# Last attention pass of a small vision tower: first half of the final sum closed early, int8 rounding left in float32, residual added in two rounded parts

## The diff under test

- The last pass: the order on TensorE is pairs 0 to 3 of tiles 0, 1; the hi products of pairs 0 to 3 of tiles 2, 3; the last unit of attention; then all that tiles 0, 1 still need; then all that tiles 2, 3 need. `attend(p, 3)` stands one group of 8 matmuls (lo, pairs 0 to 3, tiles 2, 3) and one of 16 (hi, pairs 4, 5) earlier.
- h goes into the banks as two parts in float32r, rounded by ScalarE (`round_h`) and VectorE into space of the weights.
- VectorE makes the factor of tiles 0, 1 between the two pairs of statistics, and rounds those tiles before it makes the factor of tiles 2, 3.
- The second half's int8 values stay in float32 with the magic number on them. VectorE's last subtraction is gone, TensorE transposes float32, and ScalarE takes the magic number off as a bias.
- GpSimd's second `finish` stands behind the low parts of pairs 4 and 5.
- w2 is rounded in four instructions between others; block 3 of `up` stands behind the output sum of pass 1; the first block of each `up` starts before the low parts of its input are there.

Left out of the diff: the new tiles `ident_r`, `unround` and the semaphore `h_split`, and the count that waits for the constants (6 for 5).

```diff
@@ -312,6 +315,11 @@
         for name, _, _ in loads:
             loaded[name] = sem("ld_" + name)
 
+        h_parts = [[wqkv[:, part, k, 0:2 * D] for k in range(D_OUT)] for part in (HI, LO)]
+
+        def h_pair(k):
+            return h[:, HT + 2 * k:HT + 2 * k + 2, :].rearrange("p i d -> p (i d)")
+
         def out_of(slot, i):
 
             return slot[:, i // 2, i % 2 * D:(i % 2 + 1) * D]
@@ -349,13 +357,14 @@
             pool.tensor_copy(identb[:, :], ident[:, :]).then_inc(consts, 1)
             pool.memset(mhalf[:, :], -0.5).then_inc(consts, 1)
             pool.memset(zeros[:, :], 0.0).then_inc(consts, 1)
+            pool.memset(unround[:, :], -MAGIC).then_inc(consts, 1)
 
             pool.memset(pt[:, 0, :, :], 0.0).then_inc(consts, 1)
             pool.memset(pt[:, 1, :, :], 0.0).then_inc(consts, 1)
             pool.wait_ge(loaded["tok_bias"], 16)
             pool.wait_ge(loaded["pos"], 16)
             pool.tensor_tensor(tok_bias[:, :], tok_bias[:, :], pos[:, :], ALU.add).then_inc(tokb_ready, 1)
-            pool.wait_ge(consts, 5)
+            pool.wait_ge(consts, 6)
 
             def power(k, half, first=0, last=HT):
@@ -437,12 +446,13 @@
                 else:
                     pool.wait_ge(act_emptied, A["scale", KD - 1] + 1)
                     finish(0)
-                    finish(2)
                 split_o(4)
                 split_o(5)
                 if p < PASSES - 1:
                     split_o(6)
                     split_o(7)
+                else:
+                    finish(2)
 
             power(0, 0)
             power(1, 1)
@@ -499,7 +509,13 @@
 
             def int8_transpose(half, i):
 
-                bank = a_use(("int8", half, i))[:, 0:D // 2].bitcast(BF16)
+                bank = a_use(("int8", half, i))
+                if half == 1:
+                    for k in range(KD):
+                        mm = pe.transpose(bank[:, k * P:(k + 1) * P], xn[:, i, k * P:(k + 1) * P], ident[:, :])
+                    mm.then_inc(act_full, 1)
+                    return
+                bank = bank[:, 0:D // 2].bitcast(BF16)
                 for k in range(KD):
                     mm = pe.transpose(bank[:, k * P:(k + 1) * P], xq[:, i, k * P:(k + 1) * P], identb[:, :])
                 mm.then_inc(act_full, 1)
@@ -596,9 +612,9 @@
                 if p < PASSES - 1:
                     pe.matmul(bank, identb[:, :], zeros[:, 0:1].broadcast_to([P, 2 * D]), start=True, stop=False)
                 else:
-                    pe.wait_ge(h_biased, PASSES)
-                    pe.matmul(bank, ident[:, :], h[:, HT + i:HT + i + 2, :].rearrange("p i d -> p (i d)"),
-                              start=True, stop=False)
+                    pe.wait_ge(h_split, 2)
+                    for part in (HI, LO):
+                        pe.matmul(bank, ident_r[:, :], h_parts[part][i // 2], start=(part == HI), stop=False)
 
             def out_hi(p, pairs, tiles=range(HT)):
@@ -634,16 +650,18 @@
 
             def up(half, f):
 
+                late, ready = None, None
                 if f == 0:
                     pe.wait_ge(w1_lo, 1)
-                    pe.wait_ge(xt_lo, (half + 3) * HT)
+                    pe.wait_ge(act_emptied, A["x", "ffn" if half == 1 else 1, HT - 1] + 1)
+                    late, ready = 2, lambda: pe.wait_ge(xt_lo, (half + 3) * HT)
                 split_product(a_use(("f", half, f))[:, :], lambda a, k: w1[:, a, k, f * P:(f + 1) * P],
-                              lambda b, k: xt[:, b, k, :]).then_inc(act_full, 1)
+                              lambda b, k: xt[:, b, k, :], late, ready).then_inc(act_full, 1)
 
             def down(half, s):
 
                 if s == 0:
-                    pe.wait_ge(w2_ready, 1)
+                    pe.wait_ge(w2_ready, 4)
                     pe.wait_ge(act_emptied, A["f", half, KH - 1] + 1)
                 slot, full = d_use(("down", half, s))
                 for e in range(2):
@@ -754,27 +772,32 @@
                     int8_product(0, 0)
                     int8_product(0, 1)
                     attend(p, 2)
-                for tiles in ((0, 1), (2, 3)):
-                    out_hi(p, range(4), tiles)
-                    out_lo(p, range(4), tiles)
+                first, second = (0, 1), (2, 3)
                 if p < PASSES - 1:
+                    for tiles in (first, second):
+                        out_hi(p, range(4), tiles)
+                        out_lo(p, range(4), tiles)
                     attend(p, 2)
                     fill()
                     attend(p, 3)
                     fill_more()
                     out_hi(p, (4, 5))
                     out_lo(p, (4, 5))
-                else:
-                    out_hi(p, (4, 5))
-                    attend(p, 3)
-                    out_lo(p, (4, 5))
-                if p < PASSES - 1:
                     out_hi(p, (6, 7))
                     out_lo(p, (6, 7))
                 else:
-                    for tiles in ((0, 1), (2, 3)):
-                        out_hi(p, (6, 7), tiles)
-                        out_lo(p, (6, 7), tiles)
+                    out_hi(p, range(4), first)
+                    out_lo(p, range(4), first)
+                    out_hi(p, range(4), second)
+                    attend(p, 3)
+                    out_hi(p, (4, 5), first)
+                    out_lo(p, range(4), second)
+                    out_lo(p, (4, 5), first)
+                    out_hi(p, (6, 7), first)
+                    out_lo(p, (6, 7), first)
+                    for pairs in ((4, 5), (6, 7)):
+                        out_hi(p, pairs, second)
+                        out_lo(p, pairs, second)
 
             def up_some(half, *fs):
                 for f in fs:
@@ -793,8 +816,8 @@
                 project_qk(p, 1)
 
             attention(0, 2, lambda: next_qk(1), lambda: scores(1, 0))
-            attention(1, 3, lambda: up_some(0, 0, 1), lambda: up_some(0, 2, 3))
-            up_some(0, 4, 5, 6, 7)
+            attention(1, 3, lambda: up_some(0, 0, 1), lambda: up_some(0, 2))
+            up_some(0, 3, 4, 5, 6, 7)
             turn("ffn", 4)
             down(0, 0)
             down(0, 1)
@@ -838,8 +861,15 @@
             def empty_int8(half, first=0, last=HT):
 
                 for i in range(first, last):
-                    src = filled(("int8", half, i))[:, 0:D // 2].bitcast(BF16).rearrange("p (k n) -> p k n", k=KD)
-                    act.activation(xqT[:, half, :, i * P:(i + 1) * P], src, ACT.Copy).then_inc(act_emptied, 1)
+                    dst = xqT[:, half, :, i * P:(i + 1) * P]
+                    if half == 0:
+                        src = filled(("int8", half, i))[:, 0:D // 2].bitcast(BF16)
+                        ins = act.activation(dst, src.rearrange("p (k n) -> p k n", k=KD), ACT.Copy)
+                    else:
+                        src = filled(("int8", half, i))[:, 0:D]
+                        ins = act.activation(dst, src.rearrange("p (k n) -> p k n", k=KD), ACT.Identity,
+                                             bias=unround[:, 0:1])
+                    ins.then_inc(act_emptied, 1)
 
             def split_hi(layer, piece):
@@ -974,16 +1004,23 @@
                     empty_v(p, 2)
                 if p == HALVES:
                     round_wo1()
+                if p == PASSES - 1:
+                    round_h()
                 empty_v(p, 3)
+                if p == 0:
+                    round_w2(0)
                 empty_qk(p, 4)
-                if p > 0:
+                if p == 0:
+                    round_w2(1)
+                else:
                     exp(p, 1)
                 empty_qk(p, 5)
                 if p == 0:
+                    round_w2(2)
                     exp(p, 1)
-                    round_w2()
                 empty_v(p, 4)
                 if p == 0:
+                    round_w2(3)
                     act.wait_ge(w1_lo, 1)
                 empty_o(p, 0)
                 empty_v(p, 5)
@@ -1023,15 +1060,24 @@
                     pairs = slice(k * PAIRS // 2, (k + 1) * PAIRS // 2)
                     act.activation(hi[:, :, :], raw_wo[0][:, pairs, :], ACT.Copy).then_inc(wo_hi_ready, 1)
 
+            def round_h():
+                act.wait_ge(h_biased, PASSES)
+                act.activation(ident_r[:, :], ident[:, :], ACT.Copy)
+                for k in range(D_OUT):
+                    ins = act.activation(h_parts[HI][k], h_pair(k), ACT.Copy)
+                ins.then_inc(h_split, 1)
+
             def round_wo1():
                 act.wait_ge(loaded["wo1"], 16)
                 for part in range(2):
                     pairs = slice(part * PAIRS // 2, (part + 1) * PAIRS // 2)
                     act.activation(wo1_hi[:, pairs, :], raw_wo[1][:, pairs, :], ACT.Copy).then_inc(wo_hi_ready, 1)
 
-            def round_w2():
-                act.wait_ge(loaded["w2"], 16)
-                act.activation(w2q[:, :, :], w2[:, :, :], ACT.Copy, saturate=False).then_inc(w2_ready, 1)
```

(32 more changed lines are left out.)

## What the kernel has to compute

```python
h = _L0_tok_ref(x, W, b, pos_emb)
h = h + _L0_attn_ref(_layernorm(h), Q_w, Q_b, K_w, K_b, V_w, V_b, O_w, O_b)   # passes 0, 1
h = h + _L0_ffn_ref(_layernorm(h), w1, b1, w2, b2)     # w2, relu output in a 4/3-bit float
h = h + _L1_attn_ref(_layernorm(h), W_qkv, b_qkv, W_out, b_out)               # passes 2, 3
h = h + _L1_ffn_ref(_layernorm(h), rhs)

def _L1_ffn_ref(lhs, rhs):
    lhs_scale = max(absmax(lhs, axis=2), 1e-12) / 127
    rhs_scale = max(absmax(rhs, axis=0), 1e-12) / 127
    q_lhs = clip(round(lhs / lhs_scale), -127, 127)    # int8
    q_rhs = clip(round(rhs / rhs_scale), -127, 127)
    return (q_lhs @ q_rhs) * lhs_scale * rhs_scale
```

## Baseline

| | us |
|---|---|
| median of 3 runs (lowest to highest) | 303.2 (303.0 to 303.5) |
| the profiled execution's own time, and its span | 302.9, 301.0 |
| TensorE busy / VectorE / ScalarE / GpSimd | 286.2 / 219.5 / 162.4 / 97.8 |
| last unit of attention (`attend(p, 3)`) starts on TensorE | 281.91 |
| end of VectorE's softmax work before its wait for pair 6 | 278.6 |
| sum of tiles 0, 1 closed: first statistics start on VectorE | 285.89 |
| sum of tiles 2, 3 closed: their statistics start on VectorE | 287.28 |
| largest value of tiles 0, 1 starts (`factors`) | 288.51 |
| largest value of tiles 2, 3 starts | 291.51 |
| last rounded tiles ready | 294.6 |
| last int8 product starts, and its result is taken by VectorE | 295.89, 297.02 |

### Profiler output for the unedited kernel

The page is one execution under the profiler, slowest core; times in us unless marked ns, Lnnn a source line. Parts: engine busy times, 40 slices in busy tenths (PEclk is TensorE's granted clock), DMA queues, the critical chain, the costliest instruction groups (busy, mean ns, idle before and its releaser), DMA issues.

```text
span 301.0 us, 7849 instructions
## 1 busy us (share of the span) xinstructions
PE 286.2 (95%) x3374; PEld 239.1 (79%) x3374; DVE 219.5 (73%) x436; ACT 162.4 (54%) x287; POOL 97.8 (33%) x108
## 2 busy tenths in 40 slices
PE   8999999999999999999989999999999999999932
PEld 6788788689898788898868888788889878878921
DVE  0059789999669888960598599999835859868293
ACT  1028773865644366746458544675754535786141
POOL 3010430217334103535152350020733320859313
PEclk9999999999999999999999999999999999999985
DMA  6999500000000000400570000000000000001102
GB/s 185 294 391 413 209 3 2 2 2 1 2 4 0 0 2 3 143 2 2 158 297 0 0 3 1 2 2 2 2 0 4 0 2 2 0 3 37 37 0 70
DMA packets 9282, 17.19 MB, mean 57 GB/s; under 512 B 1441, under 2 KB 6945, under 8 KB 8737
## 3 DMA queue, kind: packets, MB, share of 16 engines
q1 hardware_dynamic: 9248, 16.71, 15.8%
HBM read 15.66 MB, written 1.05 MB: 56 GB/s over the span
## 4 chain that ended last, share of the span: by engine, by line
PE 82%; DVE 9%; ACT 3%; issue 2%; SPq 2%; DMA 1%; POOL 0%; DVEq 0%; ACTq 0%
PE banks L516 45%; PE banks L584 5%; PE dslot L618 5%; PE dslot L630 5%; PE dslot L619 5%; PE dslot L562 5%; PE dslot L702 3%; PE dslot L652 2%; PE dslot L691 2%; PE banks L492 2%; DVE work L1289 2%; SPq L330 2%; DMA early<-patches_dram 1%; DVE pt L1323 1%; DVE xn L1125 1%
## 5 line engine op out<-in xcount | busy, mean ns | idle before, releaser
L516 PE MATMUL banks<-xt,wqkv 128*128 128x512 f32 x384 | 91.7, 394 | 0.8 <-ACT ot_hi L884 0.6
L516 PEld LDWEIGHTS banks<-xt,wqkv 128*128 128x128 f32 x384 | 71.6, 188 | 17.5 <-ACT ot_hi L884 1.1
L516 PE MATMUL banks<-wqkv,xt 128*128 128x512 f32 x192 | 50.9, 403 | 0.0
L1323 DVE STREAM_TRANSPOSE pt<-work 32x512 f32<-32x512 f32 x64 | 45.0, 703 | 1.2
L516 PEld LDWEIGHTS banks<-wqkv,xt 128*128 128x128 f32 x192 | 35.0, 188 | 8.1
L418 POOL TENSOR_TENSOR ot_lo<-early,ot_hi 128x512 fp32r<-128x512 f32 x16 | 20.5, 1303 | 63.6 <-ACT ot_hi L884 63.6
L418 POOL TENSOR_TENSOR ot_lo<-ot_full,ot_hi 128x512 fp32r<-128x512 f32 x14 | 17.9, 1303 | 55.3 <-ACT ot_hi L884 55.3
L1289 DVE TENSOR_TENSOR work<-dslot,alibi 32x512 f32<-32x512 f32 x32 | 22.0, 687 | 14.6 <-PE dslot L562 13.7
L619 PE MATMUL dslot<-wo_lo,ot_hi 128*128 128x256 f32 x128 | 30.4, 279 | 0.0
L1289 DVE TENSOR_TENSOR work<-dslot,keep 32x512 f32<-32x512 f32 x32 | 22.0, 687 | 7.7 <-PE dslot L562 6.8
L364 POOL TENSOR_TENSOR rstd<-veps,mhalf 128x4 f32<-128x4 f32 (+1 forms) x9 | 9.5, 1054 | 54.3 <-DVE veps L1116 54.3
(11 more groups left out here) (127 smaller groups left out, 507.9 us busy)
## 6 DMA issues: line engine op xcount, KB each, us to landing
work<-wqkv_dram SPq DMA_DIRECT2D x6, 512.0 KB, 10.0
early<-wqkv_dram SPq DMA_DIRECT2D x6, 512.0 KB, 5.1
ot<-w_dram SPq DMA_DIRECT2D x2, 1024.0 KB, 14.5
early<-patches_dram SPq DMA_DIRECT2D x2, 768.0 KB, 8.1
wo<-wo_dram SPq DMA_DIRECT2D x1, 1024.0 KB, 15.4
early<-wo_dram SPq DMA_DIRECT2D x1, 1024.0 KB, 9.4
early<-tok_w_dram SPq DMA_DIRECT2D x6, 128.0 KB, 2.7
early<-patches_dram SPq DMA_DIRECT2D x6, 128.0 KB, 2.8
```

Source lines behind the costliest of these rows:

```text
L516: mm = pe.matmul(out, lhsT(a, k), rhs(b, k), start=((k, a, b) == terms[0]), stop=((k, a, b) == terms[-1]))
L1323: last = dve.transpose(pt[rows, q % 2, :, near], S[rows, q % 2, :, :])
```

## Forecast, written ahead of the run

TensorE was taken to bound the kernel until the sum closes at 287.3 us, then a serial tail of VectorE, TensorE and ScalarE. Savings of 1.2 us (tail) and 0.4 us (upstream) made 1.6, so 301.6 us, range 300.3 to 302.8.

## On the chip

About level: a run takes 0.38% less time than it did.

The changed kernel takes 302.38 us (median of 20 runs, 300.55 to 303.83) against 303.31 us before (20 runs, 302.72 to 304.19). The ratio is 0.9962, with a 95% interval from 0.9948 to 0.9976: a gain of about 0.4%, between 0.9 us by the medians and 1.15 us by the ratio. The runs of the changed kernel lie further apart than those of the kernel before, and they fall into two groups by the mean granted clock that each run records: nine runs with 0.977 to 0.979 and a median of 303.42 us, eleven with 0.982 to 0.988 and a median of 301.17 us. The profiled run of the changed kernel is one of the nine (0.977). The runs of the kernel before for which the clock is recorded all show 0.980 or more.

The account below looks back on a forecast made before the run.

Parts of the forecast that it names:

- the early blocks: Upstream of the last pass: TensorE's one wait of 0.6 us for ScalarE may vanish with w2 in parts, saving 0.4 us.
- the part from the last pass on: Last pass and tail: last product near 295.8 instead of 297.0 us, 1.2 us saved of 2.45.
- Two more VectorE passes of about 0.6 us each: Last pass: two extra VectorE passes for the low part of h could push the last softmax back in full.
- the strongest way to a slower kernel: Last softmax pushed back, last unit waits 1.7 us, transposes eat the tail's remaining gain: 303.9 us; slower overall had 0.05.
- h in float32r saves 0.98 us of TensorE time: Before the tail: two float32r products at 0.47 us replace each float32 product of 1.06 and 0.86 us.
- The last unit of attention waits for the softmax, by 0.5 us: Last pass: TensorE reaches the last unit at about 278.1 us, while VectorE ends its softmax only at 278.6.
- The last tiles are rounded 2.45 us earlier: Tail on VectorE: first factor made before the second statistics, one subtraction dropped; rounding ends near 292.15 instead of 294.6 us.
- The float32 transposes take 1.9 us instead of 0.61: Tail on TensorE: float32 transposes cost about four times as much a column, so four take an estimated 1.9 us.
- the first pair holds the second: Tail: TensorE handles the first pair until about 292.5 us, so the second pair's transposes start late.

## Looking back

### Why the prediction was right in its direction and too large in its size

The forecast was 301.6 us, a gain of 1.6 us; measured were 302.38 us and a gain of about 1 us. That the number came out near was luck: the early blocks gained 1.4 us more than forecast, the part from the last pass on could gain 2.1 us instead of 1.2, and a loss of about 3 us in the last pass, which was not in the sum, took back more than both surpluses.

**The main cause of the outcome.** The change gains 1.8 us in the early blocks (301.45 us with them alone) and could gain 2.1 us more from the last pass on (299.37 us with the low part of h made later). It loses all of this second part to one VectorE row and, by the medians, 0.9 us of the first (here the intervals overlap). The low part of h is two subtractions of 128x512 with both inputs in SBUF; beside two subtractions of the same kind on GpSimd they took 3.54 us, and without GpSimd beside them 1.29 us. The delay holds the third exponent (262.67 us, against 259.25 with the low part made later). ScalarE takes its work in a fixed order, so the emptying of two projections behind that exponent waits too, and TensorE then waits 1.1 and 0.3 us for banks. Right behind this its granted clock falls to 1.2 GHz from 266 to about 269.4 us: the attention product of unit 1 (the second of the pass) and the scores of unit 3 (the last) took 1.99 and 1.66 us, against 1.16 and 1.14 us where the clock stayed full. The last softmax starts 2.9 us later than with the low part made later (269.97 against 267.08 us), and the last unit of attention 3.1 us later. With GpSimd moved out of the way, and nothing else, the kernel took 299.86 us; with the low part made later, in VectorE's idle time, 299.37 us; with no low part at all, 299.25 us.

The Trainium skill, "SBUF — State Buffer", section "Who interferes with whom", says that a VectorE instruction with two SBUF inputs contends with a GpSimd instruction that reads SBUF. By that rule, this case's runs agree: 3.54 us beside GpSimd, 1.29 us without it. The runs show the durations and not the port itself.

For the clock, the trace shows the fall behind a stretch of little work, TensorE being busy for 0.80, 0.07 and 0.71 us of the three microseconds from 262 to 265 us, and full speed again behind a stretch of nearly gapless work at 1.2 GHz. The Trainium skill, "TensorE: Matmul & The Clock Gate", section "What's actually happening", says that the array is throttled by default and that activity releases it; the trace agrees.

**Step by step.**

- *Two more VectorE passes of about 0.6 us each.* The price fits VectorE without GpSimd beside it (1.29 us for both), and beside GpSimd the passes took 2.7 times that. The forecast had them only as the strongest way to a slower kernel, and looked for their effect at the last unit; it came in at the third, by way of the order of work on ScalarE. What would have shown it before is that GpSimd's low parts of pairs 0 and 1 start just where the new row was to stand, in front of the third unit:

```profile
256.57 2.56 POOL L418 TENSOR_TENSOR ot_lo<-ot_full,ot_hi 128x512 fp32r<-128x512 f32 x2 [14.27 <-ACT ot_hi L884]
256.59 2.84 DVE L1289 TENSOR_TENSOR work<-dslot,alibi 32x512 f32<-32x512 f32 x4
```

- *The early blocks bring 0.4 us.* They brought 1.8 us (301.45 us with them alone). The forecast took one wait of 0.6 us that names ScalarE; two more, of 0.52 us for VectorE's normalised tiles and of 0.55 us labelled "issue", were in the same list and were left out. With block 3 of the feed-forward moved and the first blocks started without their low parts, all three are gone, though a new one of 0.50 us for ScalarE came. Which of the early edits brings how much was not measured apart.
- *h in float32r saves 0.98 us of TensorE time.* It saves 0.39 us a bank, 0.78 in all, but with the order of the change the last unit waits for the softmax anyway, so it is worth nothing in the end: 299.37 us with the rounded parts and the low one made later, 299.25 us with float32 and neither part.
- *The last unit of attention waits for the softmax, by 0.5 us.* Right: 0.48 us where nothing disturbed the pass, 0.78 us in the change.
- *The last tiles are rounded 2.45 us earlier.* It was 1.22 us (293.38 against 294.60), because the sum of tiles 0, 1 closed only 0.72 us earlier (285.17 against 285.89) and not 2. From the first statistics to the last rounding the change takes 8.2 us, and the forecast had 8.3: the order on VectorE was read correctly, its start was not.
- *The float32 transposes take 1.9 us instead of 0.61, and the first pair holds the second.* The forecast set 1.68 ns for a float32 column against 0.42 ns for a float32r one. The profile before gives 0.46 ns for the second (8.52 us for 36 products of 512 columns) and 1.68 to 2.07 ns for the first, so the ratio is 3.6 to 4.5, and 0.42 stands in no row. The transposes do not follow that ratio at all: four take 1.07 to 1.12 us at the low clock, 1.8 times the 0.61 us of the bf16 ones. TensorE was free in time, so the first pair held nothing there; ScalarE did, since it scales the first product for 0.84 us, from 293.78 us, before it empties the second pair. From the last rounding to the last product pass 2.11 us instead of 1.29. Of this 0.8 us, where about 1.2 was forecast, 0.36 us is the longer transposes (in the first pair, where nothing was in the way, the emptying starts 0.79 us behind them instead of 0.43), an estimated 0.24 us is the wait for ScalarE (by the same 0.79 us the emptying could have started at 294.27 us and starts at 294.51), and 0.18 us is the emptying itself, 0.84 us instead of 0.66. With the bf16 transposes and the subtraction put back, the kernel took 302.64 us, the same as the change within the intervals.

What stays open: the 20 runs of the changed kernel spread over 3.3 us, those of the kernel before over 1.5. The low clock in the last pass seems to come in some runs only. In nine of the 20 the mean granted clock is 0.977 to 0.979, in eleven 0.982 or more, with medians of 303.42 and 301.17 us, and 3.4 us at half clock in 300 us would lower the mean by 0.006 (an estimate from the traced run). The lower group is also there in six of the 12 runs with the bf16 transposes put back, where the VectorE row stands as in the change, and in none of the 16 runs of the kernels without the long row. But only one of the nine runs has a trace, so where the clock was low in the others is not shown, and the 2.25 us between the groups are more than the 1.35 us that the low clock cost in the traced run.

### What to carry to other kernels

Before a VectorE instruction with two SBUF inputs is put between others, look at what GpSimd does at that time: here the same two subtractions cost 1.29 or 3.54 us, and 2.5 us of a 300 us kernel hung on it (302.38 against 299.86 us). A wait that a list gives as 0.5 us for "issue", or for another engine, can still be the one that a moved block removes. And work taken off TensorE gains nothing where TensorE then waits for the next softmax: price the wait first.

### What was not expected of the hardware

- Two 128x512 float32 subtractions on VectorE with two on GpSimd beside them: 3.54 us on VectorE instead of 1.29, and 3.02 us on GpSimd instead of 2.55. VectorE lost 2.25 us, GpSimd 0.47.
- A wait of 1.1 us, with little work around it, and another of 0.3 us came before 3.4 us at 1.2 GHz in the middle of a stretch in which TensorE is otherwise busy. The low clock cost 1.35 us there (0.83 on the attention product, 0.52 on the scores), about as much as the two waits themselves.
- A float32 transpose of 128x128 costs far less than four bf16 ones: four float32 ones took 1.07 us at the low clock, four bf16 ones 0.61.
